# Paced gathers and recurrent products in split parts in a GRU with output logits

### Which function is being tuned?

```python
x  = emb_table[input_ids]                       # 2048 x 50 x 128
xp = x @ gru_kernel + bias[0]                   # 128 -> 3*128
def step(h, xt):
    rec = h @ gru_rec_kernel + bias[1]
    z = sigmoid(xz + rz)                        # xz, xr, xh and rz, rr, rh: thirds of xt and rec
    r = sigmoid(xr + rr)
    hh = tanh(xh + r * rh)
    return z * h + (1 - z) * hh
last   = hs[:, lengths - 1]                     # the mask gives the lengths
logits = last @ emb_table.T                     # 2048 x 12500
```

### What does the change do?

Two things change. In `gather`, the second, third and fourth gather of a block wait for the r product, the c product and the z product of the block three before. In the blocks of lanes 2 and 3 (`k >= K2`), each gate's float32 product of the state with the recurrent weights becomes three float32r products of high and low parts, as the logits have them. DVE splits the recurrent weights once, and splits each new state of those lanes behind the first operation of the next block's update.

```diff
+    AHEAD = QS - 1
+    def parts_of(g):
+        return g - QS * K2 + 3
...
             def gather(k, q, blk):
                 g = k * QS + q
+                ahead = g - AHEAD
                 if k > 0:
-                    pool.wait_ge(s_turned, (k - 1) * QS + q + 1)
+                    pool.wait_ge(s_turned, g - QS + 1)
                 for n in range(tiles_of(blk)):
+                    if ahead >= 0:
+                        if n == 1:
+                            pool.wait_ge(s_rec, 2 * ahead + 1)
+                        elif n == 2:
+                            pool.wait_ge(s_rec, 2 * ahead + 2)
+                        elif n == 3:
+                            pool.wait_ge(s_z_in, ahead + 1)
                     nc.gpsimd.indirect_dma_start(
...
+            def add_high(bank, high, gate, first):
+                cols = slice(gate * H, (gate + 1) * H)
+                nc.tensor.matmul(bank, w_rec_hi[:, cols], high, start=first, stop=True, skip_group_check=True)
+                return nc.tensor.matmul(bank, w_rec_lo[:, cols], high, start=False, stop=True, skip_group_check=True)
+
+            def add_low(bank, low, gate):
+                return nc.tensor.matmul(bank, w_rec_hi[:, gate * H:(gate + 1) * H], low, start=False, stop=True,
                                         skip_group_check=True)
...
-                if not start:
-                    pe.wait_ge(s_state, g + 1 - SETS)
-                add_state(r_bank, h, 1, False).then_inc(s_rec, 1)
-                add_state(c_bank, h, 2, True).then_inc(s_rec, 1)
-                add_rows(z_bank, blk, q, 0, True)
-                add_state(z_bank, h, 0, False).then_inc(s_z_in, 1)
+                if k < K2:
+                    if not start:
+                        pe.wait_ge(s_state, g + 1 - SETS)
+                    add_state(r_bank, h, 1, False).then_inc(s_rec, 1)
+                    add_state(c_bank, h, 2, True).then_inc(s_rec, 1)
+                    add_rows(z_bank, blk, q, 0, True)
+                    add_state(z_bank, h, 0, False).then_inc(s_z_in, 1)
+                else:
+                    high = state_hi[:, lane, c0:c0 + width]
+                    low = state_lo[:, lane, c0:c0 + width]
+                    pe.wait_ge(s_state_hi, parts_of(g - SETS))
+                    add_high(r_bank, high, 1, False)
+                    add_high(c_bank, high, 2, True)
+                    pe.wait_ge(s_state_lo, parts_of(g - SETS))
+                    add_low(r_bank, low, 1).then_inc(s_rec, 1)
+                    add_low(c_bank, low, 2).then_inc(s_rec, 1)
+                    add_rows(z_bank, blk, q, 0, True)
+                    add_high(z_bank, high, 0, False)
+                    add_low(z_bank, low, 0).then_inc(s_z_in, 1)
...
-            def update(k, q, blk, meanwhile=None):
+            def update(k, q, blk, meanwhile=None, behind=None):
...
                 nc.vector.scalar_tensor_tensor(out=c_bank, in0=c_bank, scalar=bias_sb[:, 1, 2:3], in1=r,
                                                op0=ALU.add, op1=ALU.mult).then_inc(s_scaled, 1)
+                if behind is not None:
+                    state_parts(parts_of(g - 1), g - 1, behind)
                 dve.wait_ge(s_z, g + 1 + SETS)
```

More of the change, by code:

```diff
@@ L112, in gru_logits @@
         w_rec_sb = sb("w_rec_sb", [P, G])
+        w_rec_hi = sb("w_rec_hi", [P, G], F32R)
+        w_rec_lo = sb("w_rec_lo", [P, G], F32R)
         bias_sb = sb("bias_sb", [P, 2, 3])
@@ L162, in gru_logits @@
         s_w_in_parts = sem("s_w_in_parts")
+        s_w_rec_parts = sem("s_w_rec_parts")
         s_math = sem("s_math")
@@ L392, in _ @@
             pe.wait_ge(s_small, 16 * 3)
+            pe.wait_ge(s_w_rec_parts, 2)
             pe.wait_ge(s_proj_dve, FULL * (TPC // 2) + 1)
@@ L407, in add_state @@
                                         skip_group_check=True)
+            def add_high(bank, high, gate, first):
[4 more added lines that the diff above has]
+                return nc.tensor.matmul(bank, w_rec_hi[:, gate * H:(gate + 1) * H], low, start=False, stop=True,
+                                        skip_group_check=True)
             def step(k, q, blk, done, meanwhile=None, after=None, start=False, started=None):
@@ L494, in _ @@
                          *units(i + K3, q, THIRD[q], lane2_tile(q), (2 * i + q // 2) * CHUNK, CHUNK,
-                                parts=3 if i == 0 and q == 0 else None))
+                                parts=parts_of(QS * K3 - 2) if i == 0 and q == 0 else None))
             for q in range(2):
@@ L502, in last_units @@
                     if first and u == 0:
-                        pe.wait_ge(s_state_lo, 4)
+                        pe.wait_ge(s_state_lo, parts_of(BLOCKS - 2))
                     if first and u == 2:
-                        pe.wait_ge(s_state_lo, 5)
+                        pe.wait_ge(s_state_lo, parts_of(BLOCKS - 1))
                     back = 0 if first and u < 2 else 1
@@ L658, in _ @@
             nc.vector.tensor_tensor(zr_bias[:], bias_sb[:, 0, 0:2], bias_sb[:, 1, 0:2], ALU.add).then_inc(s_bias, 1)
+            split(w_rec_hi[:], w_rec_lo[:], w_rec_sb[:], s_w_rec_parts)
             steps = [0]
@@ L786, in _ @@
             for lane in range(2, 4):
-                nc.vector.memset(state[:, lane], 0.0).then_inc(s_start, 1)
+                nc.vector.memset(state[:, lane], 0.0)
+                nc.vector.memset(state_hi[:, lane].bitcast(F32), 0.0)
+                nc.vector.memset(state_lo[:, lane].bitcast(F32), 0.0).then_inc(s_start, 1)
             for k in range(1, K2):
@@ L792, in _ @@
             state_parts(2, QS * K2 - 1, lanes[1])
-            for k in range(K2, K3):
+            for q in range(QS):
+                update(K2, q, SECOND[q], None, SECOND[q - 1] if q else None)
+            for k in range(K2 + 1, K3):
                 for q in range(QS):
-                    update(k, q, SECOND[q])
-            state_parts(3, QS * K3 - 2, lanes[2])
+                    update(k, q, SECOND[q], None, SECOND[q - 1])
             for k in range(K3, K4):
                 for q in range(QS):
[L799 to L803, removed]
+                    update(k, q, THIRD[q], None, THIRD[q - 1] if k > K3 or q else SECOND[QS - 1])
+            for q in range(2):
+                update(K4, q, THIRD[q], None, THIRD[q - 1])
+            state_parts(parts_of(BLOCKS - 1), BLOCKS - 1, THIRD[1])
             def copy_last(i, u, width, first=False):
```

### Where does the old version spend its time?

How to read it: one execution, slowest core, us unless ns; L and a number is a source line. 1 busy time by engine, 2 the same in 40 slices (tenths; PEclk the granted TensorE clock), 3 DMA queues, 4 the chain that set the end, 5 groups by cost and what they waited for, 6 DMA issues and landing times.

```text
span 1386.5 us, 16235 instructions
## 1 busy us (share of the span) xinstructions
PE 1182.4 (85%) x5590; PEld 797.3 (58%) x5590; DVE 691.4 (50%) x1191; ACT 686.5 (50%) x1203; POOL 791.9 (57%) x812
## 2 busy tenths in 40 slices
PE   7947778676787777777799999999999999999998
PEld 7933444343443444444466666666666668888775
DVE  6623545453554454545555545454455554544554
ACT  3522333342343333333356656565566667777644
POOL 0026767676667666776666666666666655555200
PEclk9978889988889988898899999999999999999999
DMA  8965555555545554555467877777777778889798
GB/s 286 367 178 144 152 140 154 144 148 147 150 139 152 144 152 139 148 148 147 131 192 236 256 248 237 254 231 250 255 231 250 248 249 272 281 282 285 242 358 321
DMA packets 127489, 294.21 MB, mean 212 GB/s; under 512 B 18096, under 2 KB 33456, under 8 KB 127408
## 3 DMA queue, kind: packets, MB, share of 16 engines
q0 software_dynamic: 51200, 157.34, 38.8%
q1 hardware_dynamic: 76208, 135.84, 29.1%
HBM read 171.30 MB, written 121.81 MB: 211 GB/s over the span
## 4 chain that ended last, share of the span: by engine, by line
PE 60%; another core or an unknown queue 14%; ACT 7%; DVE 7%; DMA 6%; issue 5%; POOL 0%; SPq 0%; DVEq 0%; ACTq 0%; POOLq 0%
PE r_ps L406 11%; PE c_ps L406 10%; PE z_ps L406 10%; PE x_ps L457 5%; PE c_ps L399 5%; PE x_ps L458 5%; PE x_ps L459 5%; PE r_ps L399 4%; DMA out_dram<-logits 3%; PE z_ps L399 3%; DMA gate_table<-gates 2%; DVE c_ps L765 2%; ACT gates L564 2%; ACT gates L568 2%
## 5 line engine op out<-in xcount | busy, mean ns | idle before, releaser
L335 POOL DMA_INDIRECT gathered<-gate_table,index x800 | 790.0, 988 | 504.7 <-issue 205.9
L564 ACT ACTIVATE gates<-z_ps,zr_bias 128x512 f32<-128x512 f32 (+1 forms) x250 | 151.4, 606 | 355.5 <-remote 164.1
L768 DVE TENSOR_TENSOR kept<-gates,state 128x512 f32<-128x512 f32 (+1 forms) x250 | 146.2, 585 | 255.8 <-ACT gates L564 194.5
L406 PE MATMUL r_ps<-state,w_rec_sb 128*128 128x512 f32 (+1 forms) x500 | 256.0, 596 | 0.0
L399 PE MATMUL c_ps<-ident,gathered 128*128 128x128 f32 x800 | 116.5, 261 | 161.3 <-DVE c_ps L765 141.2
L772 DVE SCALAR_TENSOR_TENSOR gates<-gates 128x512 f32<-128x512 f32 (+1 forms) x250 | 146.1, 585 | 209.5 <-issue 111.0
L406 PE MATMUL z_ps<-state,w_rec_sb 128*128 128x512 f32 (+1 forms) x500 | 236.4, 555 | 0.0
L399 PEld LDWEIGHTS c_ps<-ident,gathered 128*128 128x128 f32 x800 | 92.4, 145 | 249.8 <-DVE c_ps L765 195.5
L406 PE MATMUL c_ps<-state,w_rec_sb 128*128 128x512 f32 (+1 forms) x500 | 233.3, 550 | 0.0
L765 DVE SCALAR_TENSOR_TENSOR c_ps<-c_ps,bias_sb,gates 128x512 f32<-128x512 f32 (+1 forms) x250 | 162.2, 649 | 127.9 <-remote 56.2
L562 ACT ACTIVATE gates<-r_ps,zr_bias 128x512 f32<-128x512 f32 (+1 forms) x250 | 150.9, 604 | 138.3 <-PE r_ps L406 54.0
(11 more groups left out here) (78 smaller groups left out, 873.4 us busy)
## 6 DMA issues: line engine op xcount, KB each, us to landing
out_dram<-logits SPq DMA_DIRECT2D x192, 512.0 KB, 5.0
gate_table<-gates SPq DMA_DIRECT2D x24, 768.0 KB, 4.0
gathered<-gate_table,index POOLq DMA_INDIRECT x800
emb_rows<-in_L_rec_emb_table_dram SPq DMA_DIRECT2D x48, 256.0 KB, 4.7
out_dram<-logits SPq DMA_DIRECT2D x8, 213.0 KB, 3.9
logits<-in_r_input_ids_dram SPq DMA_DIRECT2D x1, 400.0 KB, 6.0
logits<-in_r_input_mask_dram SPq DMA_DIRECT2D x1, 400.0 KB, 6.9
gate_table<-gates SPq DMA_DIRECT2D x2, 192.0 KB, 9.2
```

The source lines that it names most:

```text
L335: nc.gpsimd.indirect_dma_start(gathered[:, q, n, :].bitcast(F32), None, table, bass.IndirectOffsetOnAxis(ap=index[:, g, n:n + 1], axis=0)) ...
L406: return nc.tensor.matmul(bank, w_rec_sb[:, gate * H:(gate + 1) * H], h, start=first, stop=True, skip_group_check=True)
L564: nc.scalar.activation(z_sb[:, b, 0:width], z_ps[:, b, 0:width], ACT.Sigmoid, bias=zr_bias[:, 0:1]).then_inc(s_z, 1)
```

### What were the times without the change?

| what | value |
|---|---|
| profiled execution's own time | 1388.52 us |
| its span | 1386.5 us |
| PE busy | 1182.4 us (85%) |
| POOL busy | 791.9 us (57%) |
| DVE busy | 691.4 us (50%) |
| ACT busy | 686.5 us (50%) |
| chain of waits, share of PE | 60% |
| chain of waits, "another core or an unknown queue" | 14% |
| ACT's z gate (L564): idle before it, and how much of that is put down to "remote" | 355.5 us, 164.1 us |

### What was predicted before the run?

PE was taken to bound lanes 2 and 3 and the halves alone. Savings of 25 us, 11 us (halves) and 12 us (lanes 0 and 1) sum to 48 us: 1338 us, 8 times in 10 between 1280 and 1372 us.

### Did it help?

The kernel now needs 0.55% less time.

The kernel took 1379.38 us (median of 15 runs, from 1376.25 to 1385.99) against 1387.28 us before, also of 15 runs. The ratio is 0.9945 with a 95% interval from 0.9932 to 0.9958: faster by about 8 us, where 48 us were forecast. The profiled execution took 1388.38 us, 9 us above the median and above the slowest of the 15, so its stages are read for their make-up and not for the small difference.

A forecast was written before the change was run, and what follows sets the result against it.

The forecast's parts named there:

- The saving on PE: PE, lanes 2 and 3 and last half blocks: three products of parts take 0.70 us, 0.23 us less a gate; 36 us counted.
- The 1.0 us a pair: Lanes 2 and 3: a full and a half block need about 1.0 us less of PE; 50 pairs would give 50 us.
- The 0.24 us a half block: Last 50 half blocks: the split products would save 0.24 us each, about 12 us more.
- Lanes 2 and 3 are bound by PE: Lanes 2 and 3: PE, busy 436.59 of 458 us, sets the time, so less PE work shortens the stage.
- the 25 us counted from it: Lanes 2 and 3 and their halves: saving counted for both lanes together, below 50 us since POOL lies close behind PE.
- POOL's 7.7 us of gathers a pair: POOL in lanes 2 and 3: six gathers of 1.02 us with about 0.28 us between two, a limit close behind PE.
- The halves alone: Last 50 half blocks, PE busy 154.98 of 155 us: 11 us counted from the split products.
- 12 us from thinner bursts: Lanes 0 and 1: gather waits thin bursts and shorten unexplained waits; up to 50 us possible, 12 us counted.
- The strongest way to slower: Added waits hold POOL back: 0.8 us lost in each of 100 first blocks, 80 us, giving 1430 us; slower overall: 0.07.
- DVE has room for the four more operations a pair: DVE, lanes 2 and 3: about 4.6 us of work a pair; about 2.3 us more fits mostly into waits for tanh.

### Why 48 us were forecast and 8 us came

**The main cause.** In the first 200 blocks the gathers hold the recurrence, not PE's products. With the same split products, two gathers a block in place of four or two took 1121 us and all gathers 1389 us; with all 800 gathers but a quarter of the rows in most of them the time was 1386 us, so it is the gathers and not their bytes. In lanes 2 and 3, where the split acts, PE's semaphore increments reach ACT, DVE and POOL late when all gathers are issued: with the split alone 38 of 63 recorded semaphore changes of the z product came over 0.5 us after its end, with one gather a block none of 100. The time that the split took off PE became idle time of PE: 21 us of these lanes before, 52 us with the split alone.

**The saving on PE was right in kind and too large.** The forecast was that three products of parts take 0.23 us less than one float32 product on 512 columns, and half that on 256, so about 50 us in lanes 2 and 3 and 12 us in the halves alone before deductions. With one gather a block the split shortened these stages from 413.4 to 378.0 us and from 159.8 to 147.2 us, that is by 35 and 13 us; the whole kernel went from 1154 to 1114 us. The 1.0 us a pair measured 0.71 us, in part because the first product of parts takes 0.31 us until the next one starts, not 0.23 us. The 0.24 us a half block behind the 12 us does not follow from half the saving, which makes 0.35 us for three gates; that 0.25 us came is luck.

**The bound of lanes 2 and 3 was wrong, and this is the step that failed: "Lanes 2 and 3 are bound by PE", with the 25 us counted from it.** It took PE's busy time, 436.59 of 458 us, as proof that PE bounds the stage, and POOL's 7.7 us of gathers a pair as a lesser limit close behind. But before the change a pair took 9.0 us with all gathers and 8.31 us with one gather a block, on the same products: 0.7 us a pair was not PE's work, whatever its busy share. It was not POOL's own work either, since its gathers and their gaps made 7.3 us a pair and it stood waiting for PE for 75.8 us of the stage. What the trace shows in its place is late signals of finished work: 31 of 68 recorded semaphore changes of the z product came over 0.5 us after its end, and none of 100 with one gather a block. With the split, PE's need fell to 7.60 us, 38 of 63 such changes came late, and the pair stayed at 9.0 us: 451.9 us before and 450.8 us after in the profiled executions, and 459.5 us with the split alone. A clue stood in the trace of before: ACT's z gate was idle 164.1 us on waits with no named releaser, 51.3 us of them in lanes 2 and 3, and a busy share does not show such waits.

**The halves alone were nearly right.** Counted were 11 us, and 7 us came in the profiled execution (159.8 to 153.2 us), 8 us with the split alone. A half block needs two gathers, and POOL waited for PE for 50.0 of the 160 us before. This stage was the one where PE's 154.98 of 155 us did mean that PE was the bound: with the float32 products it took 159.8 us with all gathers and with one gather a block.

**Lanes 0 and 1.** Counted were 12 us from thinner bursts. The profiled execution after shows 595.8 us and that before 590.9 us. The gather waits alone, with float32 products, gave a ratio of 0.9965 (0.9943 to 0.9986), about 5 us for the whole kernel. They cost nothing, then, and bring less than was counted. The strongest way to slower, 0.8 us lost a block by the added waits, did not happen.

**DVE.** That DVE has room for the four more operations a pair was right: with one gather a block a pair took 7.60 us with PE busy throughout. They added 1.4 us a pair to DVE's busy time (230.32 to 301.86 us over 50 pairs), where 2.3 us were counted.

**How the 8 us come about** is only partly shown. The split alone is at 0.9997 (0.9970 to 1.0024) and the whole change at 0.9945 (0.9932 to 0.9958), so the gather waits gain about half a per cent on top of the split, as they gain 0.35% without it. The halves' 7 us are seen in the profile both with and without the waits, and with the split alone lanes 2 and 3 gave them back. Which stage the waits help lies within the differences between executions.

**Left open.** Why increments of PE come late beside the gathers, and not those of ACT and DVE, isn't settled. They come among the increments of landing gathers, and fewer rows don't help; POOL's instruction and its 16 increments at landing were not parted, nor was it tried between two gathers a block and all of them where the lateness begins. In lanes 0 and 1 POOL's issue time is a floor in any case: four gathers of 1.01 us with 0.28 us between them make 5.2 us a block, which takes 5.9 us with all gathers and 4.0 us with one. So of the 1.9 us that the gathers cost there, an estimated 1.2 us would stay even if every signal came at once.

### What carries over to other kernels?

An engine that looks busy nearly all through a stage need not bound it: take away the suspected partner's work in a copy of the kernel (here most of the gathers) and see what the stage then costs, before products are made faster. Look first at waits that no engine's work explains; when an engine waits for a product that was done microseconds ago, the time hangs on how the signal gets through, and here a faster producer moved nothing. A queue of many small gathers is best judged by their count and by how promptly other engines' signals come beside it, not by bytes.

### What did the runs show of the hardware?

- Semaphore increments of PE can come late by microseconds while POOL issues indirect gathers. The z product that started at 313.00 us let ACT start at 324.30 us. With one gather a block such unexplained waits of the z gate came to 3.6 us from 110 to 500 us, with all gathers to 91.9 us. Increments of ACT's r and z gates and of DVE's new state were not late: none of those recorded in the first 200 blocks came over 0.5 us behind its operation.
- The cost is not in proportion to the gathers. In lanes 0 and 1, one gather a block took 402 us for 100 blocks, two took 409 us and four 591 us, all with the same products. Part of the step is POOL's own time: before, its gathers (407.5 us) and the gaps between them (112.7 us) made 520 of the 591 us.
- A gather of 32 rows takes POOL nearly as long as one of 128: 941 against 1015 ns, mean from 300 to 600 us.
- PE's granted clock was 0.88 on average in lanes 0 and 1 with all gathers and 0.99 with one gather a block: PE's idle time in the late waits costs once more. After PE stood idle for 6.31 us until 320.84 us, the granted clock from 321.9 to 323.7 us was 0.50, the lower of the two levels (1.2 of 2.4 GHz), and from the r product to the c product it took 1.83 us, against 0.93 us at 310.92 us.
- With one gather a block, a gather in lanes 2 and 3 took POOL 1080 ns beside the split products and 977 ns beside the float32 ones. The Trainium skill's page "SBUF — State Buffer" (section "SBUF: two separate sides") says that certain VectorE operations, a float32 copy within SBUF among them, lock GpSimd out of writing descriptors. The longer gathers beside VectorE's casts agree in direction; the 0.1 us is too little to be the cause here, and in the kernel before, without these casts, PE's increments come late too.
